# Layer 0 attention: values on column tiles with the value block stationary, and a native fp32 projection

**Profile.** One profiled execution on the slowest core, in us unless ns is written; L12 is line 12 of the kernel. 1 busy time (PEld: TensorE's weight loads), 2 busy tenths in 40 slices (PEclk: granted clock), 3 DMA queues, 4 the chain that ended last, 5 costly groups with the idle time before them and its releaser, 6 DMA issues. The chain is left out here.

```text
span 535.3 us, 8745 instructions
## 1 busy us (share of the span) xinstructions
PE 446.8 (83%) x2710; PEld 384.4 (72%) x2711; DVE 355.5 (66%) x855; ACT 276.2 (52%) x594; POOL 294.5 (55%) x301
## 2 busy tenths in 40 slices
PE   6287999999837699999998868755999999847884
PEld 4266999998736588888886748634999999834542
DVE  4747788887449144444444897956899998752674
ACT  2155787778620145655664645624555555413863
POOL 3326888869630235666661736416688887743110
PEclk9698999999957589999999797977999999995999
DMA  9950000000032433333331322200000000000022
GB/s 260 334 177 1 11 21 21 23 21 20 31 98 74 134 113 99 109 108 99 102 102 62 90 69 79 80 0 1 1 1 1 2 1 2 1 20 0 1 80 78
DMA packets 28181, 33.77 MB, mean 63 GB/s; under 512 B 3440, under 2 KB 23536, under 8 KB 28144
## 3 DMA queue, kind: packets, MB, share of 16 engines
q1 hardware_dynamic: 22576, 21.77, 12.5%
q0 software_dynamic: 3456, 9.44, 6.5%
q10 hardware_dynamic: 2112, 2.10, 1.3%
HBM read 23.86 MB, written 9.44 MB: 62 GB/s over the span
## 5 line engine op out<-in xcount | busy, mean ns | idle before, releaser
L971 POOL DMA_INDIRECT moe_gathered_tile<-normed_tokens,ffn_token_of_slot x40 | 38.6, 964 | 66.4 <-PE moe_ps_xt L991 39.3
L1084 DVE TENSOR_TENSOR moe_at_lo<-moe_ps_at,moe_at_hi 128x256 fp32r<-128x256 f32 x40 | 17.0, 425 | 46.7 <-ACT moe_at_hi L1053 46.7
L281 POOL TENSOR_TENSOR a_scores<-a_scores,a_score_max 128x1024 f32<-128x1024 f32 x16 | 30.5, 1904 | 28.0 <-DVE a_score_max L519 27.9
L1434 POOL TENSOR_TENSOR att_scores<-att_scores,att_recip 128x1024 f32<-128x1024 f32 x16 | 30.5, 1905 | 23.6 <-DVE att_recip L1476 23.6
L1025 PE MATMUL moe_ps_h<-ffn_w_hi,moe_xt_hi 128*128 x80 | 39.2, 490 | 0.0
L1397 PE MATMUL att_ps_y<-a_b_hi,att_pt_hi 128*128 128x256 f32 x128 | 36.3, 284 | 3.1 <-DVE att_pt_lo L1482 3.1
L1397 PE MATMUL att_ps_y<-a_b_lo,att_pt_hi 128*128 128x256 f32 x128 | 36.5, 285 | 0.0
L1397 PE MATMUL att_ps_y<-a_b_hi,att_pt_lo 128*128 128x256 f32 x128 | 36.3, 284 | 0.0
L1063 ACT COPY moe_expert_tile<-moe_ps_y 128x256 f32<-128x256 f32 x40 | 14.9, 372 | 41.0 <-PE moe_ps_y L1037 41.0
L1438 POOL TENSOR_TENSOR att_scores<-att_scores,att_score_max 128x1024 f32<-128x1024 f32 x16 | 30.5, 1905 | 6.0 <-DVE att_score_max L1486 6.0
L694 PE MATMUL a_ps_o<-a_blockv,a_pt 128*128 128x34 f32 x256 | 30.7, 276 | 3.1 <-ACT a_pt L396 2.5
(11 more groups left out here) (299 smaller groups left out, 1586.7 us busy)
## 6 DMA issues: line engine op xcount, KB each, us to landing
expert_out<-moe_expert_tile SPq DMA_DIRECT2D x40, 128.0 KB, 1.7
ffn_w_lo<-in_w SPq DMA_DIRECT2D x8, 512.0 KB, 7.9
xres<-in_x ACTq DMA_DIRECT2D x4, 512.0 KB, 8.4
ffn_w_lo<-in_w SPq DMA_DIRECT2D x8, 256.0 KB, 8.1
normed_tokens<-a_xn SPq DMA_DIRECT2D x16, 128.0 KB, 1.7
out<-xres SPq DMA_DIRECT2D x8, 256.0 KB, 2.3
second_vo_raw<-in_wo SPq DMA_DIRECT2D x8, 128.0 KB, 2.7
second_kq_raw<-in_wqt SPq DMA_DIRECT2D x8, 128.0 KB, 3.2
```

The lines of the kernel that those rows point to most:

```text
L281: pool.tensor_tensor(heads(sc[:, p, :]), heads(sc[:, p, :]), wide(mx[:, t % 2, :], KV), ALU.subtract).then_inc(cent, 1)
L971: pool.indirect_dma_start(xg[:, j % 2, :], None, xn_dram, bass.IndirectOffsetOnAxis(ap=token[:, j:j + 1], axis=0)).then_inc(x_in[j % 2], 16)
L1084: dve.tensor_tensor(al[:, p, :], ps_a[:, p, 0:FF], ah[:, p, :].bitcast(F32), ALU.subtract).then_inc(alo, 1)
L1434: pool.tensor_tensor(heads(sc[:, p, :]), heads(sc[:, p, :]), wide(rc[:, p, :]), ALU.mult).then_inc(normd, 1)
```

**Starting point.**

- Median of 3 runs: 541.8 us
- Profiled execution, its own time: 537.08 us
- Span of its trace: 535.3 us
- Mean granted TensorE clock: 0.914
- Busy in the span: TensorE, VectorE, GpSimd, ScalarE: 446.8, 355.5, 294.5, 276.2 us

**Computes.**

```python
x = x + tanh(g_xattn[0]) * _L0_xattn_ref(layernorm(x), ctx_768, Wq, bq, Wk, bk, Wv, bv, Wo, bo)
x = x + tanh(g_ffn[0]) * moe(layernorm(x))            # 8 experts, top 2
x = x + tanh(g_xattn[1]) * _L1_xattn_ref(layernorm(x), ctx_768, ...)
x = x + tanh(g_ffn[1]) * _L1_ffn_ref(layernorm(x), ...)

def _L0_xattn_ref(...):
    q, k, v = ...                                     # B, H, Nq or Nkv, D = 16
    attn = softmax(clip(einsum('bhqd,bhkd->bhqk', q, k) * scale, -1e4, 1e4))
    x = einsum('bhqk,bhkd->bqhd', attn, v).reshape(B, Nq, Cq)
    return x @ Wo + bo
```

**Modification.** The value block (two heads, 32 columns) becomes the stationary operand on one of four column tiles of the TensorE array, and the transposed probabilities stream past it: four pairs of heads fill 128 output partitions, so that o comes out transposed. A second block of ones, `blockones`, put through the same products, gives each head's sum, repeated over its 16 channels. VectorE takes the reciprocal of the whole 128 x 256 block of sums and multiplies. The transposes of o and its split in halves go; `outputs` is two native fp32 products a tile, with the gated `Wo` unsplit. `route_logits` moves to another bank and stands one turn later.

```diff
-        HP, DV = 2, D0 + 1
-        PW = HP * DV
+        HP = 2
+        PW = HP * D0
+        COLUMN_TILES = P // PW
...
-        woh, wol = sbuf("wo_hi", [P, KC, C], F32R), sbuf("wo_lo", [P, KC, C], F32R)
+        wos = sbuf("wo_scaled", [P, KC, C])
...
-        vb = sbuf("blockv", [P, B, PAIRS, PW])
+        vb, ones_of = sbuf("blockv", [P, B, PAIRS, PW]), sbuf("blockones", [P, PW])
...
-        mx, rc = sbuf("score_max", [P, 2, H]), sbuf("recip", [P, H])
+        mx, rc = sbuf("score_max", [P, 2, H]), sbuf("recip", [P, C])
...
-                def o_high(t):
-                    act.wait_ge(ot_ready, t + 1)
-                    if t >= 1:
-                        act.wait_ge(y_ready, t)
-                    act.copy(oh[:], ps_m[:, 0:C]).then_inc(ohi, 1)
...
                 def normalise(t):
                     dve.wait_ge(o_ready, t + 1)
+                    dve.reciprocal(rc[:], ps_o[:, C:2 * C]).then_inc(recd, 1)
+                    dve.wait_ge(recd, t + 1)
                     if t >= 1:
-                        dve.wait_ge(ot_ready, t)
-                    o = ps_o[:, 0:LG].rearrange("p (h d) -> p h d", d=DV)
-                    dve.reciprocal(rc[:], o[:, :, D0]).then_inc(recd, 1)
-                    dve.wait_ge(recd, t + 1)
-                    dve.tensor_tensor(on[:].rearrange("p (h d) -> p h d", d=D0), o[:, :, 0:D0], wide(rc[:], D0), ALU.mult).then_inc(onorm, 1)
+                        dve.wait_ge(y_ready, t)
+                    dve.tensor_tensor(on[:], ps_o[:, 0:C], rc[:], ALU.mult).then_inc(onorm, 1)
...
-                def o_low(t):
-                    dve.wait_ge(ohi, t + 1)
-                    dve.tensor_tensor(ol[:], ps_m[:, 0:C], oh[:].bitcast(F32), ALU.subtract).then_inc(olo, 1)
...
                 def values_of(t):
...
-                    for j in range(PAIRS):
-                        mm = nc.tensor.matmul(ps_o[:, j * PW:(j + 1) * PW], pt[:, j * P:(j + 1) * P], vb[:, t // TPB, j, :], start=True, stop=True)
-                    mm.then_inc(o_ready, 1)
+                    for k in range(KC):
+                        for half, weights in ((0, None), (C, ones_of[:])):
+                            for q in range(COLUMN_TILES):
+                                j = k * COLUMN_TILES + q
+                                mm = nc.tensor.matmul(ps_o[q * PW:(q + 1) * PW, half + k * P:half + (k + 1) * P],
+                                                      vb[:, t // TPB, j, :] if weights is None else weights,
+                                                      pt[:, j * P:(j + 1) * P], start=True, stop=True, tile_position=(0, q * PW))
+                    mm.then_inc(o_ready, 1)
+
+                def outputs(t):
+                    pe.wait_ge(onorm, t + 1)
+                    if t == 0:
+                        pe.wait_ge(woscaled, 1)
+                    else:
+                        pe.wait_ge(resd, t)
                     if t >= 4:
                         pe.wait_ge(lgd, t - 3)
...
-                def transpose_o(t):
...
-                        mm = nc.tensor.transpose(ps_m[:, k * P:(k + 1) * P], on[:, k * P:(k + 1) * P], ident)
...
-                        for l, r in split3(oh[:, k * P:(k + 1) * P], ol[:, k * P:(k + 1) * P], woh[:, k, :], wol[:, k, :]):
-                            mm = nc.tensor.matmul(ps_m[:, C:2 * C], l, r, start=(n == 0), stop=(n == KC * PASSES - 1))
-                            n += 1
+                        mm = nc.tensor.matmul(ps_m[:, C:2 * C], on[:, k * P:(k + 1) * P], wos[:, k, :], start=(k == 0), stop=(k == KC - 1))
                     mm.then_inc(y_ready, 1)
...
                     if has(i):
                         scores(i)
+                    if has(i - 7):
+                        route_logits(i - 7)
                     if has(i - 4):
-                        transpose_o(i - 4)
+                        outputs(i - 4)
                     if has(i - 3):
                         values_of(i - 3)
-                    if has(i - 4):
-                        outputs(i - 4)
...
-                    if has(i - 6):
-                        route_logits(i - 6)
```

More of the change, by code:

```diff
@@ L175, in attention0 @@
         pt = sbuf("pt", [P, HK])
-        mx, rc = sbuf("score_max", [P, 2, H]), sbuf("recip", [P, H])
+        mx, rc = sbuf("score_max", [P, 2, H]), sbuf("recip", [P, C])
         on = sbuf("o_normed", [P, C])
-        oh, ol = sbuf("ot_hi", [P, C], F32R), sbuf("ot_lo", [P, C], F32R)
         st2, mv2 = sbuf("ln_next_stats", [P, 2, 6]), sbuf("ln_next_mean_var", [P, 2, 2])
@@ L186, in attention0 @@
         ps_k, ps_bad = (ps_q, ps_m), ps_o[:, 0:NCHECK]
-        LG = PAIRS * PW
         (w_in, w1hi, w2hi, warmed, early_in, late_in, ctx_in, ctx_again, wk_in, wv_in, wq_in, wo_in, wg_in) = (sem(n) for n in (
@@ L191, in attention0 @@
         x_in = [sem(f"x_in{b}") for b in range(B)]
-        (zeroed, k_ready, kbias, khi, klo, v_ready, vdone, vdiag, gated, wqhi, wqlo, wohi, wolo) = (sem(n) for n in (
+        (zeroed, k_ready, kbias, khi, klo, v_ready, vdone, vdiag, gated, wqhi, wqlo, woscaled) = (sem(n) for n in (
             "zeroed", "k_ready", "k_biased", "k_hi_done", "k_lo_done", "v_ready", "v_copied", "bv_diagonal_done", "gate_done",
-            "wq_hi_done", "wq_lo_done", "wo_hi_done", "wo_lo_done"))
+            "wq_hi_done", "wq_lo_done", "wo_scaled_done"))
         (lnst, lnmv, lnve, lnrs, lnshift, summed, nan_ready, nan_counted, guard, wqg, blocked, kguarded) = (sem(n) for n in (
@@ L200, in attention0 @@
             "clipped", "max_done", "centred", "bias_added", "exp_done"))
[L201 to L204, removed]
+        (pt_ready, ptd, o_ready, recd, onorm, y_ready, resd) = (sem(n) for n in (
+            "pt_ready", "pt_copied", "o_ready", "recip_done", "o_normed", "logits_and_y_ready", "residual_done"))
+        (st2d, mv2d, ve2d, rs2d, sh2d, xnd, xntd, lgd) = (sem(n) for n in (
             "ln_next_stats_done", "ln_next_mv_done", "ln_next_ve_done", "ln_next_rstd_done", "ln_next_shift_done", "xn_done", "xnt_copied",
-            "logits_ready", "logits_done"))
+            "logits_done"))
         stored = [sem("xn_stored0"), sem("xn_stored1")]
@@ L261, in _ @@
                 pool.wait_ge(zeroed, 1)
+                pool.memset(ones_of[:], 0.0).then_inc(zeroed, 1)
+                pool.wait_ge(zeroed, 2)
                 for h in range(HP):
-                    pool.memset(value_cols(h)[:, :, :, D0:DV], 1.0).then_inc(zeroed, 1)
-                pool.wait_ge(zeroed, 1 + HP)
+                    pool.memset(ones_of[h * KV:(h + 1) * KV, h * D0:(h + 1) * D0], 1.0).then_inc(zeroed, 1)
+                pool.wait_ge(zeroed, 2 + HP)
                 for a in (wqs, kg, bqs):
@@ L338, in values, with wo_scaled @@
                     if b == 0:
-                        act.wait_ge(zeroed, 1 + HP)
+                        act.wait_ge(zeroed, 1)
                     for h in range(HP):
                         hs = slice(h * KV, (h + 1) * KV)
-                        act.copy(value_cols(h)[:, b, :, 0:D0],
+                        act.copy(value_cols(h)[:, b, :, :],
                                  ps_p[b % 2][hs, 0:C].rearrange("p (j h d) -> p j h d", h=HP, d=D0)[:, :, h, :]).then_inc(vdone, 1)
-                def wo_high():
+                def wo_scaled():
                     act.wait_ge(wo_in, 16)
                     act.wait_ge(gated, 2)
-                    act.activation(woh[:], wor[:], ACT.Copy, scale=gates[:, 0:1]).then_inc(wohi, 1)
+                    act.activation(wos[:], wor[:], ACT.Copy, scale=gates[:, 0:1]).then_inc(woscaled, 1)
                 def normed_next(t):
@@ L417, in _ @@
                         probs(i - 3)
-                    if has(i - 4):
-                        o_high(i - 4)
                     if has(i - 1):
@@ L425, in _ @@
                         act.wait_ge(w_in, 32 * NE)
-                        act.wait_ge(wolo, 1)
                         act.wait_ge(klo, 1)
@@ L442, in _ @@
                         values(1)
-                        wo_high()
+                        wo_scaled()
                     if i == 0:
@@ L498, in q_low @@
                                                  in1=qh[:, u % 2, m, :].bitcast(F32), op0=ALU.add, op1=ALU.subtract).then_inc(qlo, 1)
-                def o_low(t):
-                    dve.wait_ge(ohi, t + 1)
-                    dve.tensor_tensor(ol[:], ps_m[:, 0:C], oh[:].bitcast(F32), ALU.subtract).then_inc(olo, 1)
                 def logits(t):
-                    dve.wait_ge(lg_ready, t + 1)
-                    dve.tensor_tensor(lg[:, t * NE:(t + 1) * NE], ps_o[:, LG:LG + NE], c("bg"), ALU.add).then_inc(lgd, 1)
+                    dve.wait_ge(y_ready, t + 4)
+                    dve.tensor_tensor(lg[:, t * NE:(t + 1) * NE], ps_m[:, 0:NE], c("bg"), ALU.add).then_inc(lgd, 1)
                 def clip(t):
@@ L566, in _ @@
                 dve.wait_ge(guard, 2)
-                dve.wait_ge(zeroed, 1 + HP + 3)
+                dve.wait_ge(zeroed, 2 + HP + 3)
```

(33 more changed lines are left out.)

**Forecast.** TensorE was taken as the limit before, VectorE after, at 6.2 us of work a tile plus some waits. About +0.3 us on 14 steady tiles, 4 us, and nothing net in the tail gave 546 us, range 531 to 566.

**Outcome.** Run time went up by 1.8%.

The changed kernel takes 550.03 us, the median of 20 runs (546.31 to 553.72); the kernel before takes 541.65 us, the median of its 20 runs (535.95 to 548.36). The ratio is 1.0178, 95% interval 1.0146 to 1.0211: slower by 1.8%. The ratio is taken over the fast runs alone, so it is not the quotient of the two medians. The profiled execution took 547.14 us, its trace spans 545.1 us.

The account below looks back on a forecast made before the run.

Parts of the forecast that it names:

- TensorE is the limit before, and the change frees it: Layer 0's steady attention: TensorE, busy 71.32 of 72 us, limits; the change cuts its work to some 5.3 us a tile.
- The bet on overlapping column tiles: TensorE, layer 0's attention: the 32 value passes over 128 columns overlap on four column tiles, costing about 0.9 us a tile.
- The forecast TensorE work of 5.3 us a tile: Layer 0's steady tiles: 2.7 us lost, about 0.9 gained for native passes and 0.9 for overlapping column tiles.
- The sum for column tiles one after another: Slow case: 32 passes take 3.4 us, TensorE needs 7.8 us a tile, 14 tiles at +1.6 us end at about 566 us.
- The reciprocal's price, worked out from two short rows (1.8 us): VectorE's normalisation: about 6 ns an element beyond a plain operation's start, so 1.8 us for 256 elements against 0.258 for 16.
- VectorE becomes the limit and hides TensorE's gain: Layer 0's steady tiles: VectorE's work rises from 5.1 to 6.2 us a tile, the whole period before; TensorE's gain goes unused.
- Some waits remain: Layer 0's steady tiles: waits on top of VectorE's 6.2 us of work, about +0.3 us on 14 tiles, 4 us.
- Nothing net in the tail: End of layer 0's attention: copies leave the chain but the long reciprocal enters it, for no net change.

**Why the prediction was right or wrong.**

The measured cause of the slowdown (541.65 to 550.03 us, ratio 1.0178) is VectorE's reciprocal, which grew from 16 to 256 elements a partition and stands ahead of the maxima in VectorE's order. With a reciprocal of 16 elements put back alone, which leaves out the other 240 sums, the changed kernel took 531.06 us, ratio 0.9874. With a reciprocal of 272 columns put alone into the old kernel, that one took 568.25 us, ratio 1.0567: its steady tile grew from 6.41 to 7.75 us, and its tail by 13.5 us, where TensorE's granted clock was 0.50, the lower of its two levels (1.2 GHz), for 30 us.

- **TensorE is the limit before, and the change frees it: right.** It was busy 71.32 of 72 us and is now busy 59.24. The bet on overlapping column tiles held: 32 passes go out in some 0.9 us, as forecast, not one after another in 3.4. The forecast TensorE work of 5.3 us a tile was low: with the short reciprocal and the maxima ahead of the normalisation, where nothing else held TensorE up, a tile took it 5.73 us. The sum for column tiles one after another was also off: 14 tiles at +1.6 us on 541.8 make 564 us, not 566.
- **The reciprocal's price, worked out from two short rows (1.8 us): right.** It measured 1.755 us. The Trainium skill's page VectorE: DVE Perf Modes (section First, the fixed hardware budget) says that the reciprocal iterates a divide on two of the pipe's slices, with a repeat count of 8; the trace agrees in that the reciprocal is much slower than a plain operation, at 6.2 ns an element against about 1.1 (a multiply of 256 elements took 0.424 us, an add of 8 took 0.155).
- **VectorE becomes the limit and hides TensorE's gain: right in part.** It is now the fullest engine, with 6.27 us of work in a tile, close to the forecast's 6.2, and TensorE's gain goes unused. But a tile takes 7.10 us, so VectorE's work is not what sets it. The period before, which the forecast took as 6.2 us, was 6.41 in the steady tiles, so by VectorE's work alone the tile would not have grown at all.
- **"Some waits remain", at +0.3 us on 14 steady tiles, 4 us: wrong in size, and this is the step that failed.** The tile grew by 0.69 us, from 6.41 to 7.10, because VectorE idles 0.8 us of each. The forecast added work to one engine and took the waits as a remainder, with no row for their size. They come from a ring: the maxima stand behind the long normalisation, GpSimd's centring and next norm behind the maxima, then ScalarE, TensorE's tokens, scores, projection and values, and those release the normalisation. In every second tile a shorter way does the same: maxima, residual and routing logits on VectorE, then routing logits, projection and values on TensorE. With the maxima put ahead of the normalisation, and nothing else changed, the wait was gone, TensorE's idle time ahead of the token transposes fell from 7.8 to 0.4 us in 72, VectorE was busy 70.22 of 72 us, the period 6.40 us and the time 543.41 us (ratio 1.0111).
- **"Nothing net in the tail": wrong.** From the thirteenth tile's reciprocal to the last routing logits the old kernel takes 26.5 us and the new one 28.5. The forecast set shorter copies against the longer reciprocal, and the two do not cancel: with the short reciprocal put back alone the tail takes 22.4 us, so the rest of the change takes 4.1 us off it and the long reciprocal puts 6.0 on. In the tail a tile waits for the one before: VectorE idles 2.85, 1.92 and 1.92 us ahead of the last three reciprocals while TensorE does the logits, the projection and the values one after another. TensorE's granted clock over the tail was 0.86 in the old kernel, 0.83 in the new one and 0.88 with the short reciprocal, so part of these differences is the clock's; how much was not taken apart.

Together 6.2 us in the steady tiles and 2.0 in the tail, where 4 and 0 were forecast: 546 us against 550.03. That the gain on TensorE is there was shown with the short reciprocal and the maxima first together: 527.06 us, ratio 0.9774, 5.75 us a tile. With the short reciprocal alone the tile took 6.28 us, with TensorE busy 64.15 of 72 us and VectorE 53.68: below both limits the ring still held most of the gain back.

**What to carry to other kernels.**

When a product is turned so that a statistic comes out repeated over many columns, price the elementwise work on the repeated shape, and the reciprocal at its own rate: here 16 elements became 256, and 0.26 us became 1.75 on an engine that had 1.1 us to spare in a tile. Once an engine near its limit is given more work, look at what stands behind that work in its queue: an operation that others wait for belongs ahead of one that waits for them. In a software pipeline the period is the larger of the fullest engine's work and the longest ring of waits, and an estimate from work alone is a lower bound: here the fullest engine worked 6.27 us in a tile of 7.10.

**What the runs showed of the hardware.**

- VectorE's reciprocal on fp32: 0.258 us for 16 elements a partition, 1.755 for 256, 1.855 for 272. The slope is (1.755 - 0.258) / 240 = 6.2 ns an element, and the 16 more columns cost the same 6.2 ns each.
- Native fp32 matmuls on four 128 x 32 column tiles overlap fully: eight passes over 128 columns start every 0.22 us at full clock, 0.027 us a pass, where the old value passes of 34 columns on a whole 128 x 128 array took 0.107 each and the eight 128-column transposes of the new kernel 0.10 (101.72 to 102.51 us). At the lower granted clock, in the tail, the eight start every 0.43 us.
- The first weight load on the column tiles stands 0.33 us idle ("issue", 105.39 us; nine times in 72 us, 3.0 us in all), though its data were ready: `a_pt` was done at 103.73 us and the normalisation before that. A drain when the tiling changes would look like this, and the Trainium skill's TensorEngine Tiling (Array Packing), section Tiling Modes, names one; no run here took it apart.
